# Mean and variance of each norm accumulated on TensorE over both halves of the dims

### What does this kernel compute?

```python
def _layernorm(x, axis=-1, eps=1e-05):
    m = jnp.mean(x, axis=axis, keepdims=True)
    v = jnp.var(x, axis=axis, keepdims=True)
    return (x - m) / jnp.sqrt(v + eps)
...
    h = _L0_tok_ref(x, L0_tok_W, L0_tok_b)
    h = jnp.concatenate([jnp.broadcast_to(cls_tok, (h.shape[0], 1, h.shape[2])), h], axis=1)
    h = h + _L0_attn_ref(_layernorm(h, axis=-1), L0_attn_w_qkv, L0_attn_w_out, L0_attn_b_out)
    h = h + _L0_ffn_ref(_layernorm(h, axis=-1), L0_ffn_W1, L0_ffn_b1, L0_ffn_W2, L0_ffn_b2, L0_ffn_Wu, L0_ffn_bu)
```

### Which lines change?

VectorE no longer adds the two halves of the rows ahead of `mean`, nor the two halves of the squares ahead of `var`. Instead TensorE runs two accumulating matmuls for each, one for each half, and waits for the rows and for the squares themselves. The two semaphores of the sums go, and the wait that keeps `sq` until the gate's matmul has read it moves from VectorE's sum to ScalarE's squares.

```diff
@@ scalar
             def squares(ln, p):
                 act.wait_ge(hc_ready[ln], p + 1)
+                if ln == 0:
+                    wait(act, z_done, p - 1)
                 nc.scalar.activation(sq[:], hc[:], ACT.Square).then_inc(sq_ready[ln], 1)
@@ vector
-            def sum_rows(ln, p):
-
-                dve.wait_ge((h_ready, h2_ready)[ln], at(p, 2, 2))
-                if ln == 0:
-                    wait(dve, z_done, p - 1)
-                nc.vector.tensor_tensor(sq[:, 0], h[:, p % R_RING, 0, 0:N], h[:, p % R_RING, 1, 0:N], ALU.add).then_inc(hs_ready[ln], 1)
-
-            def sum_squares(ln, p):
-                dve.wait_ge(sq_ready[ln], p + 1)
-                nc.vector.tensor_tensor(sq[:, 0], sq[:, 0], sq[:, 1], ALU.add).then_inc(sqs_ready[ln], 1)
-
...
-                for f, _ in of_kind(g + 2, "mean", 0):
-                    sum_rows(0, f)
-                for p, ln in of_kind(g - 4, "mean"):
-                    sum_squares(ln, p)
...
                     for m in range(DK):
                         h2_of(b, m)
-                    sum_rows(1, b)
@@ tensor
             def mean(step, place):
                 _, p, ln = step
-                pe.wait_ge(hs_ready[ln], p + 1)
+                pe.wait_ge((h_ready, h2_ready)[ln], at(p, 2, 2))
...
-                mm(place[:, 0, 0:N], mean_w[:], sq[:, 0], start=True, stop=True).then_inc(mean_done[ln], 1)
+                for kk in range(DK):
+                    ins = mm(place[:, 0, 0:N], mean_w[:], h[:, p % R_RING, kk, 0:N], start=kk == 0, stop=kk == DK - 1)
+                ins.then_inc(mean_done[ln], 1)
 
             def var(step, place):
                 _, p, ln = step
-                pe.wait_ge(sqs_ready[ln], p + 1)
-                mm(place[:, 0, 0:N], mean_w[:], sq[:, 0], start=True, stop=True).then_inc(var_done[ln], 1)
+                pe.wait_ge(sq_ready[ln], p + 1)
+                for kk in range(DK):
+                    ins = mm(place[:, 0, 0:N], mean_w[:], sq[:, kk], start=kk == 0, stop=kk == DK - 1)
+                ins.then_inc(var_done[ln], 1)
```

More of the change, by code:

```diff
@@ L133, in vit_block @@
         h_ready = sem("h_ready")
-        hs_ready = [sem(f"hs_ready{i}") for i in range(2)]
         mean_done = [sem(f"mean_done{i}") for i in range(2)]
@@ L137, in vit_block @@
         sq_ready = [sem(f"sq_ready{i}") for i in range(2)]
-        sqs_ready = [sem(f"sqs_ready{i}") for i in range(2)]
         var_done = [sem(f"var_done{i}") for i in range(2)]
```

### Where does the old version spend its time?

One profiled execution on the slowest core, in us unless ns is written; L12 is line 12 of the kernel. 1 busy time (PEld: TensorE's weight loads), 2 busy tenths in 40 slices (PEclk: granted clock), 3 DMA queues, 4 the chain that ended last, 5 costly groups with the idle time before them and its releaser, 6 DMA issues.

```text
span 635.9 us, 8646 instructions; the slowest of 8 cores (629.6 to 635.9 us)
## 1 busy us (share of the span) xinstructions
PE 497.0 (78%) x2952; PEld 409.6 (64%) x2952; DVE 357.6 (56%) x545; ACT 295.3 (46%) x467; POOL 279.5 (44%) x231
## 2 busy tenths in 40 slices
PE   5382554685397999099889989299979999899994
PEld 2171432553275889087758779177767889889994
DVE  3420948946957775056784863246795574583211
ACT  0310087842057994113447974114568864422241
POOL 3195798933323434014332423114344444447653
PEclk9777555786578999679989989669998999999998
DMA  7559689799783547924346539923584556678861
GB/s 188 152 132 298 226 226 273 220 162 240 216 293 106 172 140 142 187 89 149 81 173 154 164 112 168 164 82 96 162 234 137 167 163 206 192 217 238 249 203 29
DMA packets 81418, 111.28 MB, mean 175 GB/s; under 512 B 22880, under 2 KB 40928, under 8 KB 81376
## 3 DMA queue, kind: packets, MB, share of 16 engines
q1 hardware_dynamic: 76240, 95.98, 56.4%
q0 software_dynamic: 4032, 14.68, 8.3%
q10 hardware_dynamic: 1104, 0.07, 0.1%
HBM read 82.29 MB, written 18.48 MB: 158 GB/s over the span
## 4 chain that ended last, share of the span: by engine, by line
PE 49%; DVE 20%; DMA 12%; ACT 8%; issue 7%; SPq 4%; POOL 1%; POOLq 0%; DVEq 0%; ACTq 0%
PE ps L893 14%; PE ps L894 12%; PE ps L895 12%; DMA q_st<-qc_l 9%; PE ps L965 4%; DVE lows L728 3%; DVE probs L740 3%; PE ps L999 3%; SPq L389 2%; ACT probs L578 2%; ACT probs L584 2%; PE ps L911 1%; DMA x<-in_xT 1%; DVE xn_l L711 1%; DVE rden L761 1%
## 5 line engine op out<-in xcount | busy, mean ns | idle before, releaser
L487 POOL TENSOR_TENSOR hid_l<-stage,hid_h 128x396 fp32r<-128x396 f32 x128 | 141.2, 1105 | 282.5 <-DVE hid_h L818 208.2
L619 ACT ACTIVATE stage<-ps,b1s 128x396 f32<-128x396 f32 x128 | 75.1, 586 | 192.4 <-PE ps L895 181.3
L893 PE MATMUL ps<-xn_h,wf 128*128 128x396 f32 x256 | 98.8, 386 | 2.4 <-issue 2.3
L893 PE MATMUL ps<-hid_h,wf 128*128 128x396 f32 x256 | 95.3, 372 | 3.1 <-POOL hid_l L487 2.0
L728 DVE TENSOR_REDUCE lows<-ps 99x4 f32<-99x788 f32 x64 | 60.1, 970 | 63.1 <-PE ps L965 63.0
L894 PE MATMUL ps<-xn_l,wf 128*128 128x396 f32 x256 | 90.2, 352 | 0.0
L895 PE MATMUL ps<-xn_h,wf 128*128 128x396 f32 x256 | 89.9, 351 | 0.0
L894 PE MATMUL ps<-hid_l,wf 128*128 128x396 f32 x256 | 89.0, 348 | 0.0
L895 PE MATMUL ps<-hid_h,wf 128*128 128x396 f32 x256 | 89.0, 348 | 0.0
L818 DVE CAST hid_h<-stage 128x396 fp32r<-128x396 f32 x96 | 38.7, 405 | 77.4 <-ACT stage L619 77.3
L740 DVE SCALAR_TENSOR_TENSOR probs<-probs,ps 99x792 f32<-99x792 f32 x64 | 62.3, 975 | 29.7 <-ACT probs L578 29.7
(11 more groups left out here) (101 smaller groups left out, 767.3 us busy)
## 6 DMA issues: line engine op xcount, KB each, us to landing
wf<-w_halves SPq DMA_DIRECT2D x256, 256.0 KB, 3.4
w_halves<-wf SPq DMA_DIRECT2D x20, 512.0 KB, 7.4
stage<-in_w POOLq DMA_DIRECT2D x16, 512.0 KB, 6.8
w_halves<-wf POOLq DMA_DIRECT2D x12, 512.0 KB, 6.1
x<-in_xT SPq DMA_DIRECT2D x3, 1188.0 KB, 8.8
k_st<-ka_h SPq DMA_DIRECT2D x16, 198.0 KB, 7.4
q_st<-qc_h SPq DMA_DIRECT2D x16, 198.0 KB, 11.5
out_rows<-rows SPq DMA_DIRECT2D x32, 52.0 KB, 2.2
```

The source lines that it names most:

```text
L487: nc.gpsimd.tensor_tensor(hid_l[:, c % H_RING], hid[:, c % X_RING], hid_h[:, c % H_RING].bitcast(F32), ALU.subtract).then_inc(hidl_ready, 1)
L619: nc.scalar.activation(hid[:, c % X_RING], ps[:, U0 + c % 2, 0:N], ACT.Relu, bias=b1s[:, expert_of(c), c % FB:c % FB + 1]).then_inc(hid_re ...
L893: mm(place, wh, mh, start=start, stop=False)
```

### How long did it take before?

| | before |
|---|---|
| time, median of 3 runs (lowest to highest) | 636.01 us (634.57 to 639.36) |
| span of the profiled execution, slowest core | 635.9 us |
| spans of the eight cores | 629.6 to 635.9 us |
| mean granted TensorE clock, slowest core | 0.863 |
| TensorE matmul (PE) busy | 497.0 us, 78% |
| TensorE weight load (PEld) busy | 409.6 us, 64% |
| VectorE (DVE) busy | 357.6 us, 56%, 545 instructions |
| ScalarE (ACT) busy | 295.3 us, 46% |
| GpSimd (POOL) busy | 279.5 us, 44% |

### What was predicted before the run?

The prediction took PE, nearly gapless from about 180 us, to set the end, and before that a norm chain through ScalarE, VectorE and PE. 6.7 + 1 - 2.5 - 2, about 3 us slower, gave 639.5 us, range 632.5 to 644.5 us.

### Did it help?

Run time went up by 1.2%.

The kernel became slower. The ratio to the kernel before is 1.0117, with a 95% interval of 1.007 to 1.0164, so about 643.4 us from 636.01 us (1.0117 x 636.01), or 7.4 us more. The median of four runs is 644.88 us (643.46 to 647.2), beside 635.92 us for four runs before. Ratios, and means over several executions, are taken from undisturbed executions alone, and the ratio is not the quotient of the two medians. The profiled execution took 644.7 us; its spans are 633.6 to 642.9 us by core, and their mean over the eight cores went from 632.1 to 637.6 us, or 5.5 us more.

The account below looks back on a forecast made before the run.

Parts of the forecast that it names:

- the 4.5 us counted as given back: Fill waits for the sums, 2.5 us, and shorter probs waits behind 180 us, perhaps 2 us, both subtracted from the loss.
- The late matmuls: Ten norm steps behind 180 us: each second fp32 matmul is unhidden and costs 0.67 us, 6.7 us longer.
- The additions behind 180 us: Ten additions on VectorE, about 6 us: PE never waited for their sums, so removing them uncovers no wait for sums.
- VectorE's relief behind 180 us: Ten additions fewer on VectorE, about 6 us, shorten PE's few waits for the attention's probs by perhaps 2 us.
- The fill: Six steps before 180 us: swapping additions for matmuls loses about 1 us; 2 to 3 us of queue waits come back.
- The other way that the prediction named: Sums' place in VectorE's queue delays fill and attention; most of 11 and 6 us returns, about 630 us; faster by over 1%: 0.09.

### Why was the prediction right in its direction and too small in its size?

The prediction said 639.5 us, 3.5 us slower, within 632.5 to 644.5 us. Measured are 7.4 us slower (1.0117 times 636.01 is 643.4 us), inside the range and near its upper end. The direction and the price of the late matmuls were right; of the 4.5 us counted as given back, 2.5 us did not come and 2 us are not shown, and it is the width of the range that holds the result. To slower by over 1%, where the measured ratio lies, the prediction gave a chance of 0.20.

The main cause of the measured outcome is the second fp32 matmul in the ten norm steps that lie behind 180 us, where PE runs nearly without a gap. With the accumulation on PE in those ten steps alone, the kernel took 1.01 of the time before (1.0045 to 1.0155), 6.4 us more; with it in the six early steps alone, 1.0025 (0.9983 to 1.0067), 1.6 us more.

- **The late matmuls, held to cost ten times 0.67 us, 6.7 us: borne out.** The chain of work that ended last went from 0.67 us for a step with one matmul to 1.33 us for a step with two, at a granted clock of 1.00, TensorE's upper level (2.4 GHz). The kernels with two matmuls in the late steps took 5.9 us longer from the first ReLU of the feed-forward to the end than those with one (the mean of three each). The Trainium skill, page "FP8 and Floating Point Precision", section "TensorE Precision Notes", has a true fp32 product go through the array in four passes. The trace agrees in size: 0.67 us for an fp32 matmul beside 0.18 us for an fp32r one of the same 396 columns, 3.7 times.
- **The additions behind 180 us, held to be hidden: borne out as far as the time tells.** PE never waited for them there, and with all sixteen additions gone and one matmul kept, the kernel took 0.9988 of the time (0.9954 to 1.0021).
- **VectorE's relief behind 180 us, counted as 2 us back: not shown.** The kernel with the late half of the change alone has both the ten matmuls and this relief, and it was 6.4 us slower (2.9 to 9.9 us), where 6.7 less 2 would be 4.7. From the first ReLU to the end, kernels without the late additions took 1.2 us less than those with them where there are two matmuls and 1.4 us less where there is one, no more than two executions of the same work differ (1.6 us).
- **The fill, counted as 1 us lost to the matmuls less 2.5 us of waits given back, 1.5 us gained: this step failed, in the waits.** The early half of the change alone cost 1.6 us (1.1 us less to 4.3 us more), and by its trace the first ReLU came 2.2 us later. The 11 us for which PE had waited for the two sums were read as partly a delay that would come back. Without the additions and with one matmul kept, the first ReLU still started at 177.3 us beside 177.4. With the additions kept and each matmul done twice it started 6.8 us later, and with the change as made, without the additions, only 1.5 us later. So in the fill the missing additions paid for part of the second matmuls and gave back nothing beyond that. The matmuls' own price was near the upper end of the 0.7 to 0.95 us counted for each: in the mean of the eight cores the six early steps took 8.3 us of PE before and 13.9 us after, 0.93 us more each. Single steps paid more. On core 0, the `var` step of the second norm went from 1.66 to 3.01 us, 1.35 us more, at a granted clock of 0.50 in both, the lower level (1.2 GHz); first the kernel before, then the kernel after:

```profile
99.21 1.66 PE L932 MATMUL ps<-sq,mean_w 128*128 128x396 f32 x2 [2.00 <-DVE sq L687]
```

```profile
95.35 3.01 PE L919 MATMUL ps<-sq,mean_w 128*128 128x396 f32 x4
```

The other way that the prediction named, to about 630 us if the sums' place in VectorE's queue delays the fill and the attention's chain, falls as well: with the additions gone and no second matmul the kernel was 0.8 us faster, with 2.9 us at the edge of the interval, where most of 17 us was to come back.

Where part of VectorE's relief in the fill went can be seen in the trace. Up to the first ReLU the six additions had taken 3.9 us in the mean of the eight cores, and VectorE's busy time fell by 2.3 us, from 100.8 to 98.5 us. Core 0 shows the rest at its largest: in the first 180 us its VectorE was busy 101.42 us before, and 101.02 us after with six additions less. Behind that it fell from 258.31 to 251.98 us. The stretches of the kernel after, on core 0 (us, then busy time of PE, PEld, DVE, ACT and POOL, the granted clock, the share of DMA time, GB/s):

```profile
95.30:98.40 3.10, 3.10 (x8) 1.29 (x6) 0.98 (x1) 3.07 (x6) 2.78 (x3) 0.50 0.88 316
104.00:114.00 10.00, 3.34 (x36) 1.85 (x35) 9.90 (x6) 2.54 (x4) 9.44 (x5) 0.50 0.86 230
0.00:180.00 180.00, 101.20 (x549) 66.22 (x550) 101.02 (x116) 63.92 (x98) 104.09 (x72) 0.72 0.82 219
180.00:636.50 456.50, 400.76 (x2436) 343.60 (x2436) 251.98 (x413) 231.67 (x370) 173.33 (x160) 0.94 0.58 157
```

The timeline of the kernel after on core 0 shows the second of these stretches (start us, us, engine, line, operation); first GpSimd, which cuts the weights into high and low parts, then VectorE's work on the norm:

```profile
104.09 2.72 POOL L469 TENSOR_TENSOR wf<-stage,ones 128x1024 fp32r<-128x1024 f32 x1 [0.50 <-DMA stage<-in_w]
106.89 2.55 POOL L472 TENSOR_TENSOR wf<-stage,wf 128x1024 fp32r<-128x1024 f32 x1
...
110.34 2.35 POOL L469 TENSOR_TENSOR wf<-stage,ones 128x1024 fp32r<-128x1024 f32 x1
```

```profile
104.00 0.57 DVE L690 TENSOR_TENSOR rt<-rt,rstd 128x396 f32<-128x396 f32 x1
104.60 2.64 DVE L692 SCALAR_TENSOR_TENSOR rt<-rt,rstd 128x396 f32<-128x396 f32 x1
107.27 2.59 DVE L694 SCALAR_TENSOR_TENSOR rstd<-rt,rstd 128x396 f32<-128x396 f32 x1
109.90 3.65 DVE L696 TENSOR_TENSOR hc<-hc,rstd 128x792 f32<-128x792 f32 x1
```

The first VectorE instruction begins just ahead of GpSimd's and takes 0.57 us. The second, of the same size, begins 0.51 us behind GpSimd's start and takes 2.64 us, and it ends 0.43 us after GpSimd's ends (107.24 beside 106.81); the next ends 0.42 us after the next (109.86 beside 109.44). VectorE stands until GpSimd is through. In the kernel before, the same two instructions that here take 2.64 and 2.59 us began while no cut of GpSimd was under way on this core and took 0.57 us each, while the ones ahead of them and behind them in the norm were caught and took 1.84 and 3.00 us. So in the fill a VectorE that comes at another time meets GpSimd elsewhere. In the mean of the eight cores the four instructions above took 5.6 us before and 6.8 us after, and 2.7 us in the first norm of either kernel. The Trainium skill, page "SBUF — State Buffer", section "SBUF: two separate sides", says that VectorE and GpSimd share a port pair under an exclusive lock, held for the whole instruction, for which a VectorE operation with two SBUF inputs competes with a GpSimd operation that reads SBUF. The trace agrees, with the ends 0.43 and 0.42 us behind GpSimd's in the rows above. That these meetings are what keeps the fill's gain from coming is not shown; that it does not come is, by the kernel without the additions and with one matmul.

### What carries over to other kernels?

Moving work pays only where it comes off an engine that bounds its stage, and is free at most where it goes to an engine that has gaps there: look at both engines stage by stage, not at the mean over the span. Gaps alone are not enough: in the fill, where PE had them, doing each matmul twice made the first ReLU 6.8 us later. Here sixteen additions of 0.6 us, ten of them hidden, were exchanged for matmuls of 0.67 us and more, ten of which stood on an engine nearly without gaps. An idle wait listed under a step need not come back when the step gets shorter: here 11 us of such waits gave back nothing by themselves. Ask what the engine would have done next, and whether that was ready.

### What did the runs show of the hardware that was not expected?

VectorE's two-operand instructions on SBUF of 396 columns take 0.57 us alone and, on core 0, up to 2.64 us when GpSimd's 2.4 to 2.7 us cut of a weight chunk is under way, and the wait stands inside the record as busy time, not as idle time ahead of it. So busy time need not fall by what is taken away: sixteen additions of 10.6 us less, in the mean of the eight cores, made VectorE's busy time 7.4 us smaller.

Two executions of the same work from the first ReLU of the feed-forward to the end differed by 1.6 us in the mean of eight cores, a fifth of the measured change; a saving of 2 us there can't be read from one trace of each.
